# First attention: rows normalised ahead of their transposition, output produced transposed

### Which function is being tuned?

```python
# b = 16 batches, 128 queries, 128 keys, H = 16 heads of width 64
g = relu(einsum('bnmd,hd->bhnm', emb, Wg) + bg)          # emb: sines and cosines of box relations
q = (layernorm(x) @ Wq.T + bq)                            # by head: b, 16, 128, 64
k = (ctx @ Wk.T + bk)
v = (ctx @ Wv.T + bv)
a = einsum('bhqd,bhkd->bhqk', q, k) / sqrt(64)
mn = softmax(log(clip(g, 1e-6)) + a, axis=-1)             # = max(g,1e-6)*exp(a), over its row sum
out = einsum('bhqk,bhkd->bqhd', mn, v).reshape(b, nq, 1024)
x = x + tanh(g_xattn[0]) * (out @ Wo.T + bo)
```

### What was edited?

The row sums are taken by VectorE as it multiplies with the gate: the product of a group is four instructions with a summed output instead of one. GpSimd then takes the reciprocal of the sums (a power of -1) and scales `Pe` in place, and the transposition waits for that. The value product has the values stationary (64 columns, in the left or right half of the array by the head's parity) and the transposed probabilities moving, so the output lands as heads x queries, two heads to 128 partitions; VectorE copies it out twice a batch, into one of two buffers. The column of ones, the division and the transposition of the output go. `job_y` runs one batch behind. On TensorE `job_t` moves behind `job_qk` and `job_v`; on ScalarE the copy of the transposed group moves behind the other evictions. GpSimd issues the loads of the second stage's weights and the first steps of that stage from within the batches (not shown: their helpers, the semaphores and the drain behind the last batch).

```diff
@@ -178,7 +178,8 @@
         qS = [sb(f"qS{i}", [128, PAIRS, 128]) for i in range(2)]
         kZ = [sb(f"kZ{i}", [128, PAIRS, 2, 128]) for i in range(2)]
         kS = [kZ[i][:].rearrange("p a b k -> p (a b) k")[:, 0:PAIRS, :] for i in range(2)]
-        Vs = [sb(f"Vs{i}", [128, NH, DK + 1]) for i in range(2)]
+        Vs = [sb(f"Vs{i}", [128, NH, DK]) for i in range(2)]
+        mone = sb("mone", [128, 1])
         st6 = sb("st6", [128, 2, 6])
         mv = sb("mv", [128, 2, 2])
         rstd = sb("rstd", [128, 2])
...
@@ -189,8 +190,7 @@
         nmx = sb("nmx", [128, 2, 4])
         sums = sb("sums", [128, 4, 4])
         rs = sb("rs", [128, 4, 4])
-        Os = sb("Os", [128, NH, DK])
-        OTs = sb("OTs", [128, PAIRS, 128])
+        OTs = [sb(f"OTs{i}", [128, PAIRS, 128]) for i in range(2)]
 
         s_ld = sem("s_ld"); s_ldx = sem("s_ldx"); s_ldb = sem("s_ldb"); s_ldw = sem("s_ldw")
         s_ldq = sem("s_ldq"); s_ldg = sem("s_ldg")
...
@@ -1574,23 +1588,39 @@
                 relations(n, n)
             for n in range(2):
                 prep(n, n)
-            for n in range(2, 5):
-                if n == EARLY:
-                    pool.wait_ge(s_row, 2)
+            for n in range(2, 4):
                 relations(n, n % 2)
                 if n == 2:
                     prep(n, 0)
-            weights(nc.gpsimd, NEST)
+            start_nest, run_nest = nest_pool(pool)
+
+            def normalise(b, g):
+
+                u = b * 4 + g
+                pool.wait_ge(s_P, u + 1)
+                nc.gpsimd.tensor_tensor(rs[:, g, :], sums[:, g, :], mone[:].to_broadcast([128, 4]), ALU.pow).then_inc(s_rs, 1)
+                pool.wait_ge(s_rs, u + 1)
+                nc.gpsimd.tensor_tensor(Pe[g % 2][:], Pe[g % 2][:], rs[:, g, :].unsqueeze(2).to_broadcast([128, 4, 128]),
+                                        ALU.mult).then_inc(s_N, 1)
 
             def body(b, par, known, it):
-                if known is None or known + 3 <= LAST:
-                    prep(b + 3, 1 - par)
-                if known is None or known + 5 <= LAST:
-                    relations(b + 5, 1 - par)
+                for g in range(4):
+                    normalise(b, g)
+                    if g == 0 and known == 0:
+                        pool.wait_ge(s_row, 2)
+                        relations(EARLY, EARLY % 2)
+                    if g == 1 and (known is None or known + 3 <= LAST):
+                        prep(b + 3, 1 - par)
+                    if g == 2 and (known is None or known + 5 <= LAST):
+                        relations(b + 5, 1 - par)
+                    if g % 2 == 1 and known in (0, 1):
+                        weights(nc.gpsimd, NEST, 2 * known + g // 2)
+                    if stop >= 2 and known is not None and known >= B - 2:
+                        start_nest(4 * (known - (B - 2)) + g)
             over_batches(pool, body, 3)
 
             if stop >= 2:
-                nest_pool(pool)
+                run_nest()
             if stop >= 3:
                 rel_pool(pool)
             if stop >= 4:
...
@@ -1653,16 +1683,16 @@
                         last = nc.scalar.activation(Pe[g % 2][:, j, :], bS[g % 2][:, 128 * j:128 * j + 128], ACT.Exp,
                                                     bias=nmx[:, g % 2, j:j + 1])
                     last.then_inc(s_exp, 1)
+                    if g < 2 and (known is None or known < LAST):
+                        evict_g(b + 1, 1 - par, 2 * g, it + par)
+                        evict_g(b + 1, 1 - par, 2 * g + 1, it + par)
+                    if known is None or known < LAST:
+                        evict_qk(b + 1, 1 - par, g)
                     if known != 0 or g > 0:
                         act.wait_ge(s_T, u)
                         wait(act, s_Of, u - 2)
                         nc.scalar.copy(PT[(g - 1) % 2][:].rearrange("p j q -> p (j q)"),
                                        bP[:, :]).then_inc(s_Te, 1)
-                    if g < 2 and (known is None or known < LAST):
-                        evict_g(b + 1, 1 - par, 2 * g, it + par)
-                        evict_g(b + 1, 1 - par, 2 * g + 1, it + par)
-                    if known is None or known < LAST:
-                        evict_qk(b + 1, 1 - par, g)
                     if g == 1 and known == 0:
                         sines(2, 0, 1)
                     if g == 2 and (known is None or known + 4 <= LAST):
...
@@ -1777,21 +1806,9 @@
                 V_.tensor_tensor(kS[par][:, 2 * g:2 * g + 2, :], bA[:, 256:512].rearrange("p (i k) -> p i k", i=2),
                                  bk[:, 2 * g:2 * g + 2].unsqueeze(2).to_broadcast([128, 2, 128]), ALU.add).then_inc(s_ke, 1)
 
-            def evict_o(b, g):
-
-                while g < 0:
-                    g += 4
-                    b = b - 1
-                OA = bO[:, 0:4 * (DK + 1)].rearrange("p (j c) -> p j c", j=4)
-                dve.wait_ge(s_Of, b * 4 + (g + 1))
-                V_.reciprocal(rs[:, g, :], OA[:, :, DK]).then_inc(s_rs, 1)
-                dve.wait_ge(s_rs, b * 4 + (g + 1))
-                V_.tensor_tensor(Os[:, 4 * g:4 * g + 4, :], OA[:, :, 0:DK],
-                                 rs[:, g, :].unsqueeze(2).to_broadcast([128, 4, DK]), ALU.mult).then_inc(s_Oe, 1)
-
-            def evict_ot(n, half):
-                dve.wait_ge(s_ot, n * 2 + (half + 1))
-                V_.tensor_copy(OTs[:, 4 * half:4 * half + 4, :].rearrange("p t q -> p (t q)"), bY1[:, :]).then_inc(s_ote, 1)
+            def evict_o(n, half, par):
+                dve.wait_ge(s_Of, n * 4 + (2 * half + 2))
+                V_.tensor_copy(OTs[par][:, 4 * half:4 * half + 4, :].rearrange("p t q -> p (t q)"), bO[:, :]).then_inc(s_Oe, 1)
 
             def evict_y(n):
                 dve.wait_ge(s_y, n + 1)
...
@@ -1857,10 +1874,8 @@
                     three, four = (known is None or known + n <= LAST for n in (3, 4))
                     if g % 2 == 0:
                         top(b, g + 1)
-                    if g == 3 or not (first or g == 2):
-                        evict_o(b, g - 3)
-                    if g == 3 and not first:
-                        evict_ot(b - 1, 1)
+                    if g == 0 and not first:
+                        evict_o(b - 1, 0, 1 - par)
                     if g == 1 and (known is None or known + 3 <= LAST):
                         prep(b + 3, 1 - par)
                     if g == 0 and (known is None or known + 2 <= LAST):
...
@@ -1868,13 +1883,13 @@
                     dve.wait_ge(s_exp, u + 1)
                     if g % 2 == 0:
                         dve.wait_ge(s_gd[par][g // 2], (it + 1) * GD)
-                    V_.scalar_tensor_tensor(Pe[g % 2][:], G[par][:, 4 * g:4 * g + 4, :], GMIN, Pe[g % 2][:], ALU.max,
-                                            ALU.mult).then_inc(s_P, 1)
+                    for j in range(4):
+                        last = V_.scalar_tensor_tensor(Pe[g % 2][:, j, :], G[par][:, 4 * g + j, :], GMIN, Pe[g % 2][:, j, :],
+                                                       ALU.max, ALU.mult, accum_out=sums[:, g, j:j + 1])
+                    last.then_inc(s_P, 1)
                     if more:
                         evict_v(1 - par, g, vjob(b, g))
                         evict_k(b + 1, 1 - par, g)
-                    if g == 2 and not first:
-                        evict_ot(b - 1, 0)
                     if g == 0 and first:
                         turns(2, 0)
                         whole(2)
...
@@ -1894,9 +1909,9 @@
                         turns_off(b + 3, 1 - par, 1)
                         clamp(b + 3, 1 - par)
                     if g == 1 and not first:
-                        evict_o(b, -1)
-                    if g == 1 and known not in (0, 1):
-                        evict_y(b - 2)
+                        evict_o(b - 1, 1, 1 - par)
+                    if g == 2 and not first:
+                        evict_y(b - 1)
                     if g % 2 == 1 and (more or g < 3):
                         top(b + (g + 1) // 4, (g + 1) % 4)
                     if known is not None and known >= B - 2:
...
@@ -1975,7 +1985,7 @@
                     g += 4
                     b = b - 1
                 u = b * 4 + g
-                pe.wait_ge(s_P, u + 1)
+                pe.wait_ge(s_N, u + 1)
                 wait(pe, s_Te, u)
                 for j in range(4):
                     last = nc.tensor.transpose(bP[:, 128 * j:128 * j + 128], Pe[g % 2][:, j, :], ident[:])
...
@@ -1987,30 +1997,19 @@
                     b = b - 1
                     par = 1 - par
                 pe.wait_ge(s_Te, b * 4 + (g + 1))
-                wait(pe, s_Oe, b * 4 + g)
+                if g % 2 == 0:
+                    wait(pe, s_Oe, b * 2 + g // 2)
                 if g == 0:
                     wait(pe, s_Ve, vjob(b - 1, 3) + 1)
-                w = DK + 1
                 for j in range(4):
```

(99 more changed lines are left out.)

### What did one profiled run look like?

The page is one execution under the profiler, slowest core; times in us unless marked ns, Lnnn a source line. Parts: engine busy times, 40 slices in busy tenths (PEclk is TensorE's granted clock), DMA queues, the critical chain, the costliest instruction groups (busy, mean ns, idle before and its releaser), DMA issues.

```text
span 739.5 us, 15453 instructions
## 1 busy us (share of the span) xinstructions
PE 610.3 (83%) x4556; PEld 464.1 (63%) x4556; DVE 529.9 (72%) x1606; ACT 468.5 (63%) x1370; POOL 227.9 (31%) x336
## 2 busy tenths in 40 slices
PE   1669999999999999997899999888887878753750
PEld 1447778788878888886667777655554555442640
DVE  5478888888888888676568779577878888871310
ACT  2368877777777777764267777487776767741210
POOL 3144111111111100013356663232244344343453
PEclk9878999999999999998999999899989999985995
DMA  8434434443333333422081000000000000012221
GB/s 256 133 78 101 100 77 97 88 99 81 93 71 96 75 92 81 95 53 50 27 315 19 0 0 1 8 8 5 9 19 17 12 19 15 6 45 72 19 21 18
DMA packets 63474, 45.68 MB, mean 62 GB/s; under 512 B 8597, under 2 KB 57150, under 8 KB 62784
## 3 DMA queue, kind: packets, MB, share of 16 engines
q1 hardware_dynamic: 59712, 42.40, 22.4%
q0 software_dynamic: 3712, 2.66, 2.5%
HBM read 15.62 MB, written 5.32 MB: 28 GB/s over the span
## 4 chain that ended last, share of the span: by engine, by line
PE 48%; DVE 22%; issue 10%; ACT 10%; DMA 5%; POOL 3%; SPq 1%; DVEq 0%; ACTq 0%; POOLq 0%
PE D L1933 5%; PE O L1933 5%; PE S L660 5%; PE O L660 4%; ACT kZ L870 4%; PE A L1054 3%; DMA out_dram<-pad 3%; PE S L1933 3%; PE A L1933 3%; PE T L1981 2%; PE S L1054 2%; POOL out_dram L1348 2%; PE T L1933 2%; PE T L1097 2%; PE A L660 2%
## 5 line engine op out<-in xcount | busy, mean ns | idle before, releaser
L1653 ACT ACTIVATE Pe<-S,nmx 128x128 f32<-128x128 f32 x256 | 74.6, 396 | 69.8 <-DVE nmx L1807 69.6
L870 ACT ACTIVATE kZ<-kZ,nmx 128x128 f32<-128x128 f32 x256 | 81.7, 395 | 54.5 <-DVE nmx L951 54.5
L1933 PEld LDWEIGHTS O<-Vs,PT 128*128 128x128 f32 x512 | 67.3, 196 | 22.2 <-issue 16.1
L1933 PE MATMUL O<-Vs,PT 128*128 128x65 f32 x512 | 67.3, 275 | 12.1 <-DVE Os L1789 12.1
L1570 POOL TENSOR_TENSOR rstd<-mv,epst 128x1 f32<-128x1 f32 x16 | 7.5, 466 | 179.4 <-DVE mv L1756 179.4
L807 POOL TENSOR_TENSOR pad<-rowM,hm_rel 128x512 f32<-128x512 f32 x32 | 33.2, 1059 | 92.1 <-ACT rowM L841 92.1
L1871 DVE SCALAR_TENSOR_TENSOR Pe<-G,Pe 128x512 f32<-128x512 f32 x64 | 44.1, 689 | 11.1 <-ACT Pe L1653 8.8
L1807 DVE TENSOR_REDUCE nmx<-S 128x4 f32<-128x512 f32 x64 | 42.6, 683 | 10.0 <-PE S L1933 9.9
L1933 PE MATMUL A<-hTs,WqT 128*128 128x128 f32 x256 | 43.7, 296 | 6.6 <-DVE kZ L1777 5.8
L458 ACT ACTIVATE kZ<-S,nmx 128x128 f32<-128x128 f32 x128 | 45.8, 390 | 3.2 <-DVE nmx L598 3.2
L1981 PEld LDWEIGHTS T<-ident,Pe 128*128 128x128 f32 x256 | 27.8, 143 | 30.8 <-issue 21.2
(11 more groups left out here) (258 smaller groups left out, 1694.1 us busy)
## 6 DMA issues: line engine op xcount, KB each, us to landing
pad<-pad SPq DMA_DIRECT2D x128, 64.0 KB, 2.0
G<-Gc SPq DMA_DIRECT2D x128, 64.0 KB
G<-pad SPq DMA_DIRECT2D x128, 64.0 KB
ctxS<-ctxT_dram SPq DMA_DIRECT2D x32, 64.0 KB, 2.2
slot_rows<-blank SPq DMA_DIRECT2D x1, 1048.0 KB, 7.8
pad<-slot_rows SPq DMA_DIRECT2D x8, 131.0 KB, 2.8
pad<-rel_bias_dram SPq DMA_DIRECT2D x1, 1024.0 KB, 4.9
pad<-mask_dram SPq DMA_DIRECT2D x1, 1024.0 KB, 7.0
```

The lines of the kernel that those rows point to most:

```text
L870: last = nc.scalar.activation(P4[g][:, j, :], P4[g][:, j, :], ACT.Exp, bias=nmx[:, g % 2, j:j + 1])
L1653: last = nc.scalar.activation(Pe[g % 2][:, j, :], bS[g % 2][:, 128 * j:128 * j + 128], ACT.Exp, bias=nmx[:, g % 2, j:j + 1])
L1933: return M(o, l, r, start=start, stop=stop)
```

### How long did it take before?

| | |
|---|---|
| time, median of 3 runs | 746.75 us (740.5 to 751.56) |
| the profiled execution's own time, and its span | 741.3 us, 739.5 us |
| busy shares of the span: TensorE, VectorE, ScalarE, GpSimd | 83%, 72%, 63%, 31% |
| granted TensorE clock, mean | 0.941 |
| chain that ended last: TensorE, VectorE, issue, ScalarE, GpSimd | 48%, 22%, 10%, 10%, 3% |
| one GpSimd add of 128x1 (line 1570) | 466 ns |
| the same reduction of row maxima (line 1807) in the chain, one batch apart | 192.46 us, 211.96 us |

### What did the forecast say?

The prediction took TensorE as nearly the limit of the first attention, with VectorE setting the pace alongside it after the change. Saving 1.3 us times 15 batches, 20 us, off 746.75 gave about 727 us, range 704 to 748.

### Did it help?

The edit cost 0.82% of the run time.

| | before | after |
|---|---|---|
| median of 20 executions | 750.49 us (739.65 to 753.94) | 751.72 us (746.98 to 758.47) |
| the profiled execution's own time, and its span | 741.3 us, 739.5 us | 754.91 us, 753.1 us |
| busy: TensorE, VectorE, ScalarE, GpSimd | 610.3, 529.9, 468.5, 227.9 us | 603.0, 544.1, 471.8, 362.3 us |
| granted TensorE clock, mean | 0.941 | 0.911 |

The ratio is 1.0082, with a 95% interval of 1.005 to 1.0113: the kernel became slightly slower, by less than 2%. The ratio leaves disturbed executions out and so is not that of the two medians, which is 1.0016. The 13.6 us between the two profiled spans overstate the difference: the first reduction of the second stage starts at 358.5 us before and at 365.4 us after, 6.9 us later, and the rest arises in stages whose code the change leaves as it was.

The account below looks back on a forecast made before the run.

Parts of the forecast that it names:

- the transposes of the output go from TensorE: First attention, TensorE: removing the output's transposes saves 13.3 us in eleven batches, 1.2 us each.
- the value products, with 64 stationary columns in alternate halves of the array, run two at a time: First attention, TensorE: 1.4 us more goes per batch if column halves pair; part expected, about 2 us of TensorE in all.
- the split of the gate product costs VectorE 2.1 us a batch: First attention, VectorE: 16 pieces of about 0.30 us, 4.8 instead of 2.7 us; VectorE stays or gains half a microsecond.
- GpSimd can take about 8 us a batch: First attention, GpSimd: takes 1.04 us and a power of 0.5 to 1 us per group; idle in 50 of 60 us.
- the longer way from exponential to transposition has slack: First attention: GpSimd's step lengthens this way, but the transposition was moved behind two other jobs; no size given.
- The sum, 1.3 us off each batch: First attention: TensorE and VectorE together set the pace near 18.1 us a batch; 1.3 us times 15 batches saves 20 us.
- The way to the other side: First attention, VectorE: summed pieces cost 0.45 us each, a batch over 20.5, total 764 us; chance of over 2% slower 0.12.

### Why was the prediction wrong?

The forecast was 727 us and a gain of over 2%; the kernel became 0.8% slower (ratio 1.0082, interval 1.005 to 1.0113). The main cause is that GpSimd's scaling of the probabilities, a stream of 128x512 from and to SBUF once per group of heads, holds up VectorE in its work for the box relations. Four VectorE instructions of the box relations, unchanged by the diff, went from 692, 420, 427 and 420 ns to 1194, 925, 1190 and 1104 ns, and in all VectorE lost 2.8 us of each batch. About two thirds of that were lost beside the scaling, the rest beside two streams for the box relations that GpSimd ran before too. With the scaling alone replaced by a small power of the same length the kernel took 737.31 instead of 751.72 us. With a small power and such a stream added per group to the kernel before, for nobody's use, it took 1.056 times as long, and with a second small power in place of the stream 0.9955 times. In the last batches, which have no box relations on VectorE beside them, a batch took 16.5 us with the change and the scaling in it against 18.2 before: what the change gained there it lost again, and more, in the batches with box relations and at the hand-over to the second stage.

Step by step:

- That the transposes of the output go from TensorE, 1.2 us a batch: right.
- That the value products, with 64 stationary columns in alternate halves of the array, run two at a time: right. They cost 1.5 us less a batch; 1.4 was the figure if they paired, of which only part was put into the sum (by the rows it was worked from, 45.3 us for 355 records against 26.7 for 368 of the score products, it should have been 1.7). The Trainium skill, "TensorEngine Tiling (Array Packing)", section "When to Use Tiling", has a twofold column tiling where the stationary side is at most 64 wide; the trace agrees, with 82 ns of busy time per record where it was 128.
- That the split of the gate product costs VectorE 2.1 us a batch, so that VectorE stays where it was: too high. Pieces of 128x128 follow each other every 0.21 us, not 0.30, and the readout of the sum (81 ns) overlaps the next piece; the split cost 1.0 us (3.68 instead of 2.72). With the 2.4 us that the reciprocals and normalisations took out, VectorE would have gained 1.4 us a batch without the blocking, an estimate from these durations. The split still isn't free: with one instruction per group again the kernel took 744.29 us, 7 less.
- That GpSimd can take about 8 us a batch because it was idle in 50 of 60 us: this step failed. Idle time of GpSimd is not free time for a stream, because VectorE pays for it. The trace of the kernel before already had one instance. There the addition of the output's offset, 128x128, starts on VectorE within an instruction of GpSimd's box relations:
```profile
191.35 1.04 POOL L1561 TENSOR_TENSOR pad<-valM,valN 128x512 f32 x1 [2.38 <-DVE pad L1739]
```
```profile
191.98 0.55 DVE L1800 TENSOR_TENSOR X<-X,bob 128x128 f32 x1
```
It takes 0.55 us there, and 0.29 in the run with a single small GpSimd addition per group. One such meeting a batch cost little, an estimated 0.3 us: with two powers per group added to the kernel before, the addition took 0.29 us and the batch 19.2 instead of 19.5. With four scalings a batch, the excess of VectorE's instructions beside GpSimd's streams of 128x512 grew from 2 to 34 us between 102 and 318 us.
- That the longer way from exponential to transposition has slack: right inside the stage. With 2 us of GpSimd work per group, or with a single small addition, a batch took 18.65 and 18.6 us once the scaling's stream was gone. At the end of the stage it was wrong: GpSimd's last groups stand ahead of the next stage's first norms and keys, and the hand-over grew from 10.6 to 13.2 us.
- The sum, 1.3 us off each batch and so 18.1 us: in the batches from 76 to 220 us 20.4 was measured, and 18.65 with the scaling's stream taken away. So 1.75 us is what the stream costs there. It has two parts. Batches with full clock take 19.8 us, 1.2 more than 18.65. And every second one takes 21.0, as TensorE, which now stands for want of VectorE's results, runs at 1.2 GHz for 3.4 us; that adds the other 0.55 us on average. The 0.55 us between 18.65 and 18.1 can't be called an error of the sum alone, since GpSimd's own two box-relation streams still held VectorE up in that run, for some 12 us between 102 and 318 us; how far the batch would come without them no run shows. The 1.3 us were not worked out from the terms beside them (2 us off TensorE, 0 to 0.5 off VectorE).
- The way to the other side that was named, 0.45 us per piece of the summed product "through the sum's readout or GpSimd traffic beside it": it had the right neighbour and the wrong victim. The pieces took 0.29 us; the traffic hit the instructions of the box relations. Its terms, 18.6 us of work and 2.9 of waits, add up to 21.5 us a batch and not to the 20.5 behind its 764 us. The batch came to 20.4, but only in the batches from 76 to 220 us, and the kernel to 751.72.

The Trainium skill, "SBUF — State Buffer", section "Who interferes with whom", has GpSimd share VectorE's second pair of SBUF ports, with the later comer blocked for the whole instruction, if VectorE's is a `tensor_scalar` in the fast mode that uses both ports or has two SBUF inputs while GpSimd reads SBUF. By that rule the trace agrees: the `tensor_scalar` lines lose up to 0.84 us each and a product of two SBUF tiles 0.7 (692 to 1408 ns), while the row-maximum reductions from PSUM stay at 676 ns and the output's copies from PSUM at 677. GpSimd's power of 128x4, which reads and writes SBUF for 1.01 us by the trace, did not hold such instructions up: ten `tensor_scalar` of 128x512 that lay wholly inside one took 426 to 428 ns. There the measurement decides.

What stays open: how much of the 10 us that one small addition gains over two powers is due to it, as the profiled executions show 6.6 by the start of the second stage; what GpSimd's own box-relation streams still cost; and what makes the stages behind differ from one execution to the next. These took between 381.1 and 395.7 us in the seven profiled executions, and the clock of the third stage was 0.97 in the one before and 0.91 in that after.

### What carries over to other kernels?

Before work goes to GpSimd, list what VectorE runs at the time: a stream of GpSimd over SBUF lengthened VectorE's instructions that have two SBUF inputs, and the `tensor_scalar` from SBUF to SBUF that take 420 ns for 128x512; this can turn an engine with slack into the one that sets the pace. A cheap test is to add the stream to the old kernel, into scratch that nobody reads: here that showed 5.6% before any of the change was needed. Run beside it the same with a small instruction of the same length, so that order and waits stay as they are. When TensorE is relieved, ask too who feeds it next, since lower clock came on top of its gaps here.

### What did the runs show of the hardware?

- A VectorE `tensor_scalar` on 128x512 float32 in SBUF takes 420 ns alone and up to 1.26 us beside a GpSimd stream of 1.04 us: one that started 0.13 us behind the stream ended 0.28 us after it. GpSimd loses too when it comes second (1.22 instead of 1.04 us).
- A GpSimd power of 128x4 takes 1.01 us and leaves VectorE untouched (426 to 428 ns for ten `tensor_scalar` inside it), though it lasts as long as the scaling of 128x512 (1.08 us). It takes up to 1.54 us itself where VectorE runs such instructions.
- A VectorE product with summed output on 128x128 costs 0.21 us in a row of four; the readouts of 81 ns hide beneath the next piece.
- Only what VectorE runs at the time makes the stream dear: the batches without box relations took 16.5 us with the scaling and with a power in its place.
- Value products with 64 stationary columns in alternate halves of the array cost 82 ns of TensorE per record, against 128 ns with 128 stationary columns and 65 moving.
- TensorE's granted clock fell to 1.2 GHz for 3.4 us in every second batch of the changed kernel up to 213 us and of the old one with the stream added, behind gaps in TensorE's work (2.44 of 4 us busy), and in no batch in the middle of the stage where the stream was taken away.
